# Cross attentions and their closing work in another order on all engines of a four-layer kernel

## The diff under test

Nothing is computed otherwise but for the weights of the interpolation, whose formula takes fewer instructions. What changes is the order on all five engines, and the buffers that it needs:

- Scores run 13 blocks ahead of `weighted` in the first five groups and up to two groups ahead later (`behind`), with new places for them (`CROSS_PLACES`) and new waits in `place_free`. `max_turn`, `spread_turn` and the first subtractions of a group stand in three steps, one after the other. Subtractions go up to five blocks ahead, and the exponents follow one step behind them (`exp_end`).
- The order of the first units is changed, and the folding of weights (`fold`) moves from step 6 to before the first step.
- `weighted` takes one query tile after the other, each over all keys of the block, and signals each tile (`summed`) so that `finish` can begin with the first tile.
- The closing work is spread further: `turn`, `gate` for u at b=0 and 1, `x_turn(u)` at b=5, `first_products(u)` at b=6, its second product at b=0 of the next group; v: `interpolate` b=2, `turn` at the end of b=3 (behind that step's scores), `gate` b=4, the rest in the next group at b=2, 3 and 4. DVE and ACT have the matching pieces as `early_step`, `middle_step` and `late_step`.
- `xb` alternates between two banks, so `x_turn(i)` waits for tile i-2; a fourth token buffer is taken (in the place of a bias that is no longer needed).
- The rows of `sub2char` are split in four chunks, the high part of the first two on ACT; the late weights are loaded earlier and converted over four steps instead of one.

```diff
-            HEAD = 3
+            LEAD = 13
...
+            for m in range(first[1] + LEAD - first[1], first[SG - 1]):
+                behind[m - LEAD].append(m)
...
             for g in range(SG + 2, NG):
                 for b in range(count[g]):
-                    behind[first[g - 1] + b - 2].append(first[g] + b)
+                    behind[first[g - 1] + b - (4 if g == SG + 2 else 5)].append(first[g] + b)
...
             def spread_step(g):
-                return -1 if g == 0 else max_step(g) + (0 if g > SG else 1)
+                return -1 if g == 0 else max_step(g) + 1
 
             def open_from(g):
-                return -1 if g == 0 else spread_step(g) + (1 if g >= SG else 0)
+                return -1 if g == 0 else spread_step(g) + 1
...
-            sub_end = [reached(n, 3) for n in range(-1, NBLK)]
-            high_end = [reached(n, 2) for n in range(-1, NBLK)]
+            sub_end = [reached(n, 5) for n in range(-1, NBLK)]
+            exp_end = [sub_end[0]] + sub_end[0:NBLK]
+            high_end = [min(reached(n, 2), e) for n, e in zip(range(-1, NBLK), exp_end)]
...
-                    return score_bank[1] if i == LAST else banks[1]
+                    return score_bank[1] if i == LAST else banks[1 + i % 2]
...
-                        for j, k in enumerate(keys_of(n)):
-                            for t in range(GROUPS[g][1]):
-                                if opens(n) and j == 0 and g:
-                                    pe.wait_ge(finished, tiles_before[g - 1] + min(t + 1, GROUPS[g - 1][1]))
+                        for t in range(GROUPS[g][1]):
+                            if opens(n) and g:
+                                pe.wait_ge(finished, tiles_before[g - 1] + min(t + 1, GROUPS[g - 1][1]))
+                            dst = weighted_bank[t][0:chunk(g, t), :]
+                            for j, k in enumerate(keys_of(n)):
...
+                            if closes(n) and t + 1 < GROUPS[g][1]:
+                                m.then_inc(summed, 1)
...
-                        if 0 < i < LAST:
-                            pe.wait_ge(out_done, i)
+                        if i == 1:
+                            pe.wait_ge(finished, NC)
+                        elif 1 < i < LAST:
+                            pe.wait_ge(out_done, i - 1)
...
+                    def closing_step(b, u, v):
+                        if b == 0 and real(u - 2):
+                            second_product(u - 2)
+                        if b == 1 and real(u):
+                            gate(u)
+                        if b == 2 and real(v - 2):
+                            x_turn(v - 2)
+                        if b == 2 and real(v):
+                            interpolate(v)
+                        if b == 3 and real(v - 2):
+                            first_products(v - 2)
+                        if b == 4 and real(v - 2):
+                            second_product(v - 2)
+                        if b == 4 and real(v):
+                            gate(v)
+                        if b == 5 and real(u):
+                            x_turn(u)
+                        if b == 5 and real(u + 2):
+                            interpolate(u + 2)
+                        if b == 6 and real(u):
+                            first_products(u)
...
                         weighted(n)
-                        if real(u) and b == 0:
+                        if b == 0 and real(u):
                             turn(u)
...
+                        for m in behind[n]:
+                            score(m)
+                        closing_step(b, u, v)
+                        if b == 3 and real(v):
                             turn(v)
-                        for g in range(1, SG):
+                        for g in range(1, NG):
+                            if max_step(g) == n:
+                                max_turn(g)
                             if spread_step(g) == n:
                                 spread_turn(g)
...
                         b, u, v = post(n)
+                        if closes(n):
+                            finish(group_of[n], 0)
+                        early_step(b, u, v)
...
+                        for m in behind[n - 1] if n else ():
+                            maximum(m)
                         for m in range(sub_end[n], sub_end[n + 1]):
                             subtract(m)
```

## The computation

```python
# third layer, on char = layernorm(x), sub = ctx; scale = 1/16
Q_char, K_sub, V_sub = lin(char, Wq_c), lin(sub, Wk_s), lin(sub, Wv_s)
char2sub = softmax(Q_char @ K_sub.T * scale) @ V_sub          # 2048 x 256
Q_sub, K_char, V_char = lin(sub, Wq_s), lin(char, Wk_c), lin(char, Wv_c)
sub2char = softmax(Q_sub @ K_char.T * scale) @ V_char         # 1601 x 256
sub2char = interpolate_rows(sub2char, 2048)                   # 2048 x 256
gate = sigmoid(concat(char2sub, sub2char) @ Wg.T + bg)
x = x + gate * char2sub + (1 - gate) * sub2char
# fourth layer, on z = layernorm(x): softmax over 8 logits, count those over 0.3,
# scale the first two experts' products by count * p, then one output matrix
x = x + ((z @ expert_W) * scale).sum() @ out_W.T
```

## Where the time went without the edit

| | us |
|---|---|
| median of 3 runs | 1100.87 (1098.93 to 1103.83) |
| profiled execution, its own time | 1102.15 |
| its span, first to last instruction | 1100.3 |
| busy PE | 967.1 (88%) |
| busy DVE | 735.5 (67%) |
| busy ACT | 588.6 (53%) |
| busy POOL | 392.6 (36%) |

### One profiled run, no edit

How to read it: one execution, slowest core, us unless ns; L and a number is a source line. 1 busy time by engine, 2 the same in 40 slices (tenths; PEclk the granted TensorE clock), 3 DMA queues, 4 the chain that set the end, 5 groups by cost and what they waited for, 6 DMA issues and landing times.

```text
span 1100.3 us, 19396 instructions
## 1 busy us (share of the span) xinstructions
PE 967.1 (88%) x6934; PEld 907.7 (82%) x6934; DVE 735.5 (67%) x1704; ACT 588.6 (53%) x1241; POOL 392.6 (36%) x607
## 2 busy tenths in 40 slices
PE   9999998999999999989889999999787687687575
PEld 8899996788999999878788989898787687687574
DVE  7677876686888888456656666656656646646654
ACT  6456665334777777433557556655544444445432
POOL 4424555172343432354000000001973544443451
PEclk9999999999999999999999999999988888888786
DMA  7200000214887886321200000001000000000000
GB/s 218 78 1 1 1 2 1 77 58 140 275 264 259 269 253 215 94 83 53 77 1 1 2 1 1 2 1 54 1 1 11 10 21 10 14 16 10 15 20 20
DMA packets 50950, 72.39 MB, mean 66 GB/s; under 512 B 5489, under 2 KB 33777, under 8 KB 50865
## 3 DMA queue, kind: packets, MB, share of 16 engines
q1 hardware_dynamic: 45152, 55.81, 16.3%
q0 software_dynamic: 5024, 14.42, 3.9%
q10 hardware_dynamic: 688, 1.05, 0.3%
HBM read 59.34 MB, written 11.93 MB: 65 GB/s over the span
## 4 chain that ended last, share of the span: by engine, by line
PE 29%; DVE 11%; ACT 5%; issue 3%; POOL 3%; ACTq 0%; DVEq 0%; POOLq 0%
PE wide L43 4%; PE wide L45 4%; PE wide L44 3%; PE wide L2108 3%; PE wide L2110 3%; PE wide L2109 3%; PE bank L43 2%; PE bank L44 2%; PE bank L45 2%; DVE Fx L2680 1%; PE bank L2132 1%; POOL CT_lo L2549 1%; DVE rows L2659 1%; ACT Fx L2330 1%; DVE X L2780 1%
## 5 line engine op out<-in xcount | busy, mean ns | idle before, releaser
L2108 PE MATMUL wide<-V_hi,pt 128*128 128x258 f32 x400 | 124.2, 310 | 16.0 <-DVE X L2707 7.0
L2110 PE MATMUL wide<-V_hi,pt 128*128 128x258 f32 x400 | 119.4, 299 | 0.0
L2109 PE MATMUL wide<-V_lo,pt 128*128 128x256 f32 x400 | 119.0, 298 | 0.0
L2108 PEld LDWEIGHTS wide<-V_hi,pt 128*128 128x128 f32 x400 | 83.0, 207 | 18.3 <-DVE pt L2685 17.5
L2547 POOL CAST CT_hi<-X 128x256 fp32r<-128x256 f32 x13 | 7.8, 600 | 226.1 <-PE bank L2110 226.0
L2659 DVE TENSOR_TENSOR rows<-rows,Fx 128x512 f32<-128x512 f32 (+2 forms) x63 | 40.6, 645 | 68.3 <-ACT Fx L2330 68.1
L2109 PEld LDWEIGHTS wide<-V_lo,pt 128*128 128x128 f32 x400 | 82.9, 207 | 0.2
L2110 PEld LDWEIGHTS wide<-V_hi,pt 128*128 128x128 f32 x400 | 82.6, 206 | 0.0
L2345 ACT ACTIVATE Fx<-Fx 128x512 f32<-128x512 f32 (+2 forms) x71 | 41.7, 587 | 67.1 <-DVE Fx L2680 67.1
L43 PE MATMUL bank<-rx_hi,expert_w_hi 128*128 128x256 f32 x256 | 73.5, 287 | 1.5 <-PEq L1100 1.5
L45 PE MATMUL bank<-rx_hi,expert_w_lo 128*128 128x256 f32 x256 | 71.5, 279 | 0.0
(11 more groups left out here) (519 smaller groups left out, 3677.5 us busy)
## 6 DMA issues: line engine op xcount, KB each, us to landing
sraw<-w1T SPq DMA_DIRECT2D x14, 512.0 KB, 5.1
sraw<-w3T SPq DMA_DIRECT2D x14, 512.0 KB, 6.1
sraw<-w2T SPq DMA_DIRECT2D x14, 512.0 KB, 7.0
raw_even<-w1T SPq DMA_DIRECT2D x11, 512.0 KB
raw_even<-w3T SPq DMA_DIRECT2D x11, 512.0 KB
raw_even<-w2T SPq DMA_DIRECT2D x11, 512.0 KB
routed_results<-rys POOLq DMA_DIRECT2D x15, 256.0 KB
X<-x SPq DMA_DIRECT2D x4, 512.0 KB, 6.4
```

The costliest lines, as they stand in the source:

```text
L2108: pe.matmul(dst[:, 0:D + 2], hi[:, x], v_hi(k), start=opens(n) and j == 0, stop=False)
L2109: pe.matmul(dst[:, 0:D], hi[:, x], v_lo(k), start=False, stop=False)
L2110: m = pe.matmul(dst[:, 0:D + 2], lo[:, x], v_hi(k), start=False, stop=closes(n) and k == keys_of(n)[-1])
```

## On the chip

Run time went down by 8.2%.

The changed kernel takes 1009.81 us (median of 4 runs, 1009.29 to 1012.05), beside 1099.90 us (4 runs, 1097.31 to 1103.83) for the kernel before on the same chip: a ratio of 0.918 [0.915, 0.921]. 998 us were forecast, with 980 to 1036 as the range. So 90 of the 102.5 us of gain are there. The span is 1010.2 us where it was 1100.3.

What follows compares the result with a forecast made beforehand. Waits between engines, with the slow clock behind them, were taken to set the time. Gains 63.5 + 10 + 18 + 14 - 3 = 102.5 us take 1102.15 to 999.7, median forecast 998, range 980 to 1036.

Steps and rivals of the forecast that it cites:

- The signs named for the steady groups: No PE waits over 1 us at the old places, clock 1.00, 28 to 29 us a group, DVE busy over 80%.
- The sign named for the end: After the last `weighted`: an end of 24 to 30 us would show the forecast right.
- Entry and context groups: 534 to 769 us: of 24.4 us idle and slow clock, 6 stay; gain 18 (12 to 23).
- Cross groups: Five groups, 828 to 1035 us: 28.7 us each, 207 us become 143.5; gain 63.5 (37 to 71).
- the walk through a group in PE's time: One new cross group step by step, b=0 to 6: PE needs 26.7 us, 27.7 with the seams of turns.
- The place with 0.2 us of cover: `first_products(v-2)` at b=3: `x_split` ready after 2.7 us against 2.9 of PE work; called the tightest place.
- half of it: Rival: tightest place fails, DVE constantly late, 34.5 us per cross group; gains 60.5, median 1040; chance 0.13.
- Groups 6 and 7: 769 to 828 us: of 14.3 us idle and slow clock, 4 stay; gain 10 (4 to 14).
- opening of group 7: PE's idle 6.3 us ahead of group 7 would go, as scores of group 8 now stand there.
- Last group and end: 1035 to 1076 us: 27 instead of 41, gain 14 (8 to 19); from 1076 on 3 lost (0 to 6).
- The rule that spoke against it: DVE steps with two SBUF inputs contend with GpSimd's SBUF reads, the second blocks; denser work would cost DVE time.
- the rival that DVE is stretched by POOL: Two-input DVE steps in cross groups stretched as 0.41 to 0.96: 46 us a group, 1117 us; chance 0.05.

Runs made afterwards that it cites:

- the lightened kernel: Changed kernel, but in groups 8 to 12 the low half of the exponents is computed for half of its columns only; 1004.73 us, ratio 0.914.
- the run with the doubled low half: Changed kernel, but in groups 8 to 12 the low half is computed once more for half of its columns; 1026.68 us, ratio 0.934.
- the edit of that order: Changed kernel with VectorE's last two late weights a step later and the low half of 7.0 ahead of the first finish of group 6; 1007.97 us.
- the run with narrow ones: Changed kernel, but GpSimd splits the joined rows tile by tile, 256 columns per instruction in place of 512 to 1024; 1010.08 us, ratio 0.919.
- both places put right: Changed kernel with the end's order, the joined rows split tile by tile, and VectorE's order at the change from group 6 to 7; 995.28 us, 0.906.
- the run with more GpSimd work: Changed kernel with two more GpSimd steps of 512 columns for each tile from 2 to 11, between its tents and its inverse; 1017.05 us, 0.925.

## Afterwards

### Why the prediction held, and where it didn't

The time lies in the range, and in the narrower one that was given to the forecast itself (982 to 1017 us). The signs named for the steady groups all came: waits of 0.4 us, a clock of 1.00, 28.2 us a group, DVE over 80% busy. The sign named for the end, 24 to 30 us behind the last `weighted`, did not: it is 39.3 us, where the kernel before has 33.7.

*Entry and context groups*, 18 forecast, 20.8 measured. The waits that remain are 3.2 us. The first `weighted` came at 581.4 us, behind the 580 that the text named as a bad sign, 1.9 later than before, and the openings gave that back.

*Cross groups*, 63.5 forecast, 63.6 measured, and its parts as well: the walk through a group in PE's time gave 26.7 and with seams 27.7, and the floor that the lightened kernel shows is 27.0; 1.0 us was set for DVE, and 1.2 it is. The text gives no row for that 1.0, so that it came so near is luck. The place with 0.2 us of cover is the one that fails, by 0.4. The clock is 1.00 there, DVE busy 88%. What the text didn't see is how hard that edge is. It gave "half of it" 0.13 with a constant lateness of DVE, and the run with the doubled low half shows that 3.0 us of DVE are 2.8 us of the group.

*Groups 6 and 7* up to the last `weighted` of 7, 10 forecast, 3.1 measured, below its bounds (4 to 14). The step that failed is the "opening of group 7": "the wait goes, as scores of group 8 now stand there". It went at one engine and came back at another, since on DVE the late weights, now spread over these steps, and `finish` stood ahead of the low half (4.1 us); the edit of that order took 2.6 of it away. The other 3.8 us are a wait for the tops; POOL's wide steps are 1.5 of them, by the run with narrow ones. These two waits are all that PE idles there, 7.9 us, where the forecast left 4 with the slow clock.

*Last group and end*, 14 - 3 = 11 forecast, 8.2 - 5.6 = 2.6 measured. This term is 8.4 us short and groups 6 and 7 are 6.9; with 2.8 us more than forecast at the entry, that is the 12.4 us by which the whole gain is short. The step read 1035 to 1076 us as one group, took DVE's busy time as its bound ("27 instead of 41") and 3 us for the tiles that now come later, as if both could run side by side. But that stretch holds a wait of 7.3 us for `add` in the last block of group 12, as in the five groups before, and it ends inside the closing chain, whose waits did not go (13.4 and 14.3 us). In the kernel before:

```profile
1042.98 0.66 PE L2150 MATMUL bank<-ident,sraw 128*128 128x128 f32 x2 [7.28 <-DVE X L2785]
```

The end is a chain in PE's queue: the products of 13 stood ahead of the gate of 15 and waited for DVE. Another order gave 8.0 us of the stretch back, so it was that order and not the amount of work. With both places put right the kernel takes 995.28 us, where 998 were forecast: what was missing lies in these two places.

*The rule that spoke against it.* The text held the rival that DVE is stretched by POOL at 0.05, since the wide steps were 684 ns in the median beside POOL. In groups 9 to 11 it is 683 again. The rival's price of 2.3 times per step is met only beside long steps of two kinds on POOL, in group 6 (below); in the steady groups most of POOL's time goes to steps of another kind, beside which DVE is hardly longer.

### What to carry to other kernels

When the waits of a group are taken away, work out the order on the second busiest engine as carefully as on the first: here VectorE at 88% had no cover left for its low halves, and what was added to them came out in the time almost in full. The end of a kernel is a chain, not a sum of busy times: find in the trace where the last group really ends, walk on from there step by step, and let no step that waits stand ahead of one whose operands are there. An edit that changes nothing alone can be worth something once the wait behind it is gone, so try such edits together.

### What was not expected of the hardware

A VectorE step with two operands in SBUF that begins while a GpSimd `TENSOR_TENSOR` or `CAST` on SBUF runs lasts until that step's end and about 0.55 us more at 512 columns: 2.55 us beside one of 2.41 that began 0.41 earlier, 2.88 beside one of 2.66, 1.52 beside the second of the added pair (859.82 and 859.27); alone it takes 0.68. Beside GpSimd steps of 256 columns it took 1.23 at most. So the price goes by the length of one GpSimd instruction, not by GpSimd's busy share. A VectorE copy with one operand is stretched as well (0.42 to 1.30 us, three times). A VectorE step whose second operand lies in a bank was not: 0.68 us in the middle of two such GpSimd steps in the run with more GpSimd work:

```profile
841.00 2.60 POOL L2625 TENSOR_TENSOR rows<-rows 128x512 f32<-128x512 f32 x2
```
```profile
841.18 0.68 DVE L2721 TENSOR_TENSOR Fx<-Fx,bank 128x512 f32<-128x512 f32 x1
841.77 0.93 DVE L2726 TENSOR_TENSOR pt<-Fx,pt 128x512 fp32r<-128x512 f32 x1
```

And beside GpSimd's `TENSOR_SCALAR` steps, which read SBUF too, most VectorE steps with two operands in SBUF keep their time. Here one lies wholly inside such a step, in the changed kernel:

```profile
807.48 1.08 POOL L2579 TENSOR_SCALAR V_lo<-rows 128x256 fp32r<-128x256 f32 x1
```
```profile
807.81 0.68 DVE L2696 TENSOR_TENSOR rows<-rows,Fx 128x512 f32<-128x512 f32 x1
```

The Trainium skill, page "SBUF — State Buffer", section "Who interferes with whom", has the first three: two SBUF inputs contend with a GpSimd read, a copy can through its two-port mode, one SBUF input without that mode doesn't, and the second comer stands still. The rows beside `TENSOR_TENSOR` and `CAST` agree with it. Those beside `TENSOR_SCALAR` do not as the sentence stands, since it makes no difference between GpSimd's instructions; why they differ is open. So the prediction's word, that the trace agrees in part, holds. That the added steps of GpSimd cost the steady group 0.3 us per us, and not more, is left open too: which of them fell beside a two-operand step was not varied.
